# Two attentions in a vision tower: row halves of neighbouring score products, and value products two pairs at a time

## The diff under test

Two edits. In the causal attention a new function works out beforehand which `mx` unit is sent beside which `qk` unit, and gives it the other row half; each pair of `mx` units still has one unit on each half, so that only the order within a pair changes, and the reader of the maxima follows. In the first attention two pairs of key tiles go in one step, once the second of them is due; the seventeenth pair of a group goes alone.

```diff
         ahead = sent_before()
+
+        def opposite_halves():
+
+            beside, sent = [None] * MU, 0
+            for n in range(EU):
+                sent = max(sent, ahead[n] - 1)
+                if sent < ahead[n]:
+                    beside[sent] = n % 2
+                    sent += 1
+            y = []
+            for n in range(0, MU, 2):
+                first, second = beside[n], beside[n + 1]
+                h = 1 - first if first is not None else second if second is not None else 0
+                y += [h, 1 - h]
+            return y
+
+        maxima_half = opposite_halves()
...
# in mx(n, p) on TensorE and in reduce_max(n) on VectorE
-                kb, a, y = r // (2 * q_tiles(g)), r // 2 % q_tiles(g), n % 2
+                kb, a, y = r // (2 * q_tiles(g)), r // 2 % q_tiles(g), maxima_half[n]
...
# first attention
-                    if n >= g2 * NT + (A_FIRST if j2 == 0 else min(2 * j2, NT - 1) + A_PV):
-                        pv(g2, j2)
-                        next_pv += 1
+                    last = min(j2 + 1, NPAIR - 1)
+                    if n >= g2 * NT + (A_FIRST if j2 == 0 else min(2 * last, NT - 1) + A_PV):
+                        for j in range(j2, last + 1):
+                            pv(g2, j)
+                        next_pv += last + 1 - j2
```

## The computation

```python
# part 1, "first attention": no mask, one head of 64
q = jnp.einsum('bnd,ed->bne', x, Wq)
k = jnp.einsum('bnd,ed->bne', x, Wk)
sim = jnp.einsum('bid,bjd->bij', q, k) * scale
out = jnp.einsum('bij,bjd->bid', jax.nn.softmax(sim, axis=-1), x)
...
# part 2, "causal attention": 4 heads of 16, 2 key/value heads
scores = jnp.einsum('bhtd,bhsd->bhts', q, k) / jnp.sqrt(jnp.float32(HD))
scores = jnp.where(causal[None, None], scores, jnp.float32(-1e+30))
att = jax.nn.softmax(scores, axis=-1)
y = jnp.einsum('bhts,bhsd->bhtd', att, v)
```

## The kernel as it stood

| | |
|---|---|
| time before, median of 3 (lowest, highest) | 3135.28 us (3129.71, 3136.03) |
| the profiled execution: its time, its span | 3130.18 us, 3127.9 us |
| TensorE, VectorE, ScalarE busy, whole span | 81%, 63%, 47% |
| 650 to 750 us (first attention): TensorE, VectorE, ScalarE busy; granted clock | 100.00, 56.09, 52.07 us; 1.00 |
| 1350 to 1450 us (causal attention): the same | 99.43, 83.20, 66.59 us; 0.93 |
| 1650 to 1750 us (causal attention): the same | 99.96, 88.35, 54.16 us; 0.66 |
| 1250 to 2060 us: maxima of the causal attention on VectorE, busy; idle before them | 646.6 us in 1043; 142.4 us, of which 85.6 ended by a TensorE `mx` product |
| causal value products (8 instructions of one call), start to start of the next product | 0.56 us with 256 columns, 0.34 us with 128 |

### One profiled run, no edit

One profiled execution on the slowest core, in us unless ns is written; L12 is line 12 of the kernel. 1 busy time (PEld: TensorE's weight loads), 2 busy tenths in 40 slices (PEclk: granted clock), 3 DMA queues, 4 the chain that ended last, 5 costly groups with the idle time before them and its releaser, 6 DMA issues.

```text
span 3127.9 us, 50390 instructions
## 1 busy us (share of the span) xinstructions
PE 2541.7 (81%) x19151; PEld 1132.9 (36%) x19151; DVE 1974.9 (63%) x3649; ACT 1460.6 (47%) x2768; POOL 350.1 (11%) x358
## 2 busy tenths in 40 slices
PE   4269999999999659999999999998699993641350
PEld 1043444444444233444445443435344442231240
DVE  7646555555555485888878887733577778862014
ACT  3144555555555543667784787743444443120110
POOL 5400000000000020000000000000340000404426
PEclk8659999999999865999995999975699995855685
DMA  1300000000000000000000000000000000000313
GB/s 54 95 1 1 1 1 1 1 1 1 1 1 1 1 33 1 2 2 2 2 2 2 2 2 2 2 1 1 1 1 1 1 1 26 0 0 10 54 35 45
DMA packets 49561, 30.46 MB, mean 10 GB/s; under 512 B 43886, under 2 KB 45596, under 8 KB 48956
## 3 DMA queue, kind: packets, MB, share of 16 engines
q1 hardware_dynamic: 44332, 21.05, 2.6%
q0 software_dynamic: 5008, 6.40, 1.1%
HBM read 16.25 MB, written 12.13 MB: 9 GB/s over the span
## 4 chain that ended last, share of the span: by engine, by line
PE 71%; DVE 12%; POOL 7%; issue 5%; ACT 2%; DMA 1%; SPq 1%; POOLq 0%; DVEq 0%; ACTq 0%; PEldq 0%
PE PS L679 10%; PE PS L1996 10%; PE PS L1974 9%; PE PS L643 8%; PE PS L1984 7%; PE PS L662 7%; PE PS L1094 3%; PE PS L1067 3%; DVE A L866 2%; POOL A L2115 2%; PE PS L1072 2%; POOL XN L1725 2%; POOL expert_rows L1719 2%; PE PS L665 2%; PE PS L647 1%
## 5 line engine op out<-in xcount | busy, mean ns | idle before, releaser
L866 DVE TENSOR_REDUCE A<-PS 128x2 f32<-128x512 f32 (+1 forms) x1156 | 716.7, 669 | 209.3 <-PE PS L662 102.2
L782 ACT ACTIVATE A<-PS 128x512 f32<-128x512 f32 (+1 forms) x1220 | 615.9, 543 | 304.4 <-PE PS L643 178.8
L2300 DVE TENSOR_REDUCE A<-PS 128x1 f32<-128x384 f32 x726 | 398.8, 555 | 331.8 <-PE PS L1984 314.7
L2097 ACT ACTIVATE A<-PS,A 128x384 f32<-128x384 f32 x726 | 417.2, 581 | 350.1 <-PE PS L1974 328.7
L662 PE MATMUL PS<-A 48*128 48x256 f16 (+1 forms) x2312 | 487.9, 296 | 10.9 <-DVE A L866 7.6
L643 PE MATMUL PS<-A 50*128 50x256 f16 (+2 forms) x2440 | 459.8, 277 | 5.5 <-ACT A L782 4.1
L679 PE MATMUL PS<-A 128*17 128x256 f32 (+2 forms) x4880 | 382.1, 387 | 0.0
L1984 PE MATMUL PS<-A 128*128 128x384 f16 x1452 | 355.1, 329 | 1.4 <-ACT A L353 0.7
L1974 PE MATMUL PS<-A 128*128 128x384 f16 x1452 | 354.8, 329 | 0.0
L1996 PE MATMUL PS<-A,XN 128*64 128x384 f32 x1452 | 323.3, 511 | 0.0
L643 PEld LDWEIGHTS PS<-A 50*128 50x128 f16 x2440 | 186.2, 98 | 268.0 <-ACT A L782 187.6
(11 more groups left out here) (370 smaller groups left out, 2623.3 us busy)
## 6 DMA issues: line engine op xcount, KB each, us to landing
expert_rows<-zeros POOLq DMA_DIRECT2D x1, 3072.0 KB, 15.7
A<-expert_rows SPq DMA_DIRECT2D x4, 768.0 KB, 9.2
expert_outputs<-A SPq DMA_DIRECT2D x8, 320.0 KB
tokens_scratch<-A SPq DMA_DIRECT2D x1, 2048.0 KB, 6.7
A<-A SPq DMA_DIRECT2D x128, 1.0 KB
H<-tokens_scratch SPq DMA_DIRECT2D x2, 992.0 KB
A<-in_xpad SPq DMA_DIRECT2D x1, 1584.0 KB, 8.3
A<-in_f_w SPq DMA_DIRECT2D x2, 704.0 KB, 4.8
```

The costliest lines, as they stand in the source:

```text
L782: nc.scalar.activation(PB[:, t % SLOTS, 2 * y:2 * y + 2, lo:hi], s_[:, :, lo:hi], ACT.Exp, scale=1.0 / SS).then_inc(b_ex, 1)
L866: nc.vector.tensor_reduce(MXB[:, m % 2, k:k + 2, kb], s_[:, :, 0:w], AX.X, ALU.max).then_inc(b_s1f, 1)
L2097: nc.scalar.activation(PT[:, n % PTS, :], PS[:, n % 3, 0:GW], ACT.Exp, scale=msc[:, 3:4]).then_inc(a_ex, 1)
L2300: nc.vector.tensor_reduce(MX[:, gi % 2, u, jj:jj + 1], PS[:, 3 + n % 3, 0:GW], AX.X, ALU.max).then_inc(a_s1f, 1)
```

## Forecast, written ahead of the run

It took TensorE to bound the first attention and VectorE's maxima most of the causal attention. From 3135 us it took 37 for the first and 20 for the second, giving 3078 us, range 3050 to 3108.

## On the chip

The kernel now needs 2.8% less time.

The kernel takes 3047.68 us (median of 4 runs, 3038.32 to 3060.70) against 3135.66 us before. The ratio is 0.9723, with a 95% interval of 0.9681 to 0.9765, so the change saves about 87 us. The profiled execution took 3038.32 us, the lowest of the four; its span is 3036.1 us, 91.8 us less than the 3127.9 us before, so what is read from the profiles adds up to a little more than 87.

The account below looks back on a forecast made before the run.

Parts of the forecast that it names:

- the account of the first attention: First attention: TensorE sets the end; pairing value products saves eight seams in each of 22 groups, 37 us, all on the path.
- the causal term: Causal attention: opposite row halves save 15 us in lone catching-up units and a few more elsewhere, 20 us in all.
- the granted clock as a danger: Causal attention: TensorE, with shorter work between waits for VectorE, gets a tenth less clock, costing about 80 us; about 3160 us.
- The seam in the first attention: First attention: two pairs in a row save one leaving and one entering of the value products, about 0.21 us, 176 times.
- the leaving: First attention: leaving the value products costs about 0.12 us independent of columns, estimated from the causal value products.
- no new wait for an exponential buffer: First attention: the later first pair costs no buffer wait, as eight exponential buffers cover it.
- lone units: Causal attention, 34 groups, some four catching-up units each, half on the same half: 0.22 us gained on each of those, 15 us.
- VectorE bounds most of the stage: Causal attention: VectorE's maxima, about 0.61 us a unit, bound most of it; only its 142 us of idle time can shrink.
- The stretch at 0.66: Causal attention before the change: one stretch where TensorE was granted a clock of 0.66, cited as the sign of less clock.

## Looking back

### Why the prediction was too cautious

The prediction said 3078 us, at least 3050: 57 us saved, 37 in the first attention and 20 in the causal one. The kernel took 3047.68 us, 87 us less than before. The direction held, and so did the account of the first attention; both terms were too small, the second by more than half. The step that failed is the causal term: it let only a few units after each change of query group gain and took the granted clock as a danger only, which made 20 us, and the stage lost 48.9. The main cause of the outcome is divided almost evenly between the two edits: with two pairs of value products in a row alone the kernel was 41 us faster (ratio 0.9870), with the opposite row halves alone 52 us (0.9834), and in the profiles the first attention lost 43.3 us and the causal attention 48.9.

**The seam in the first attention: right, slightly undersized.** A seam is one passage of TensorE from score products to value products and back. The prediction took 0.09 us for entering the value products and 0.12 us for leaving them, the second from another kind of value product, and multiplied by the 176 seams saved. Measured, two pairs in a row hold TensorE 1.44 us instead of twice 0.80, and a period of two pairs is 4.15 us instead of 4.40. So a seam is worth 0.25 us, 0.16 of it in leaving (twice 0.80 less 1.44), and 176 x 0.25 = 44 us, close to the 43.3 that the stage lost. The term that was mis-sized is the leaving, 0.12 against 0.16. That no new wait for an exponential buffer would arise also held: the steady period lost the whole seam. The Trainium skill's page TensorEngine Tiling (Array Packing), section Tiling Modes, states that changing the tiling mode drains TensorE; the trace is in line with that, with 0.25 us for each change from full-width score products to half-width value products and back, but it cannot tell the change of mode from the change of type (f16 to f32) that comes with it.

**The halves in the causal attention: the mechanism right, the number of places wrong.** Here a `qk` unit (scores for the exponentials) and an `mx` unit (scores for the maxima) are sent side by side in 1072 places; both used the same half of TensorE's rows in 537 of them before and in 45 after. The prediction counted only lone units after a change of query group (one `qk` and one `mx` unit between two calls of value products), two of them on one half in each group at 0.22 us, 15 us, and added 5 for the rest. A lone unit did go from 0.54 us to 0.33. But the number of places where it matters was too low. One query group of 52 score units, with the granted clock at 1.00 in both (2.4 GHz), before and then after. The columns are the stretch; its length; the busy time of TensorE, its weight loads, VectorE, ScalarE and GpSimd; the granted clock is the third number from the right:

```profile
1475.20:1514.50 39.30, 38.88 (x449) 16.11 (x452) 34.78 (x62) 29.02 (x55) 0.00 (x0) 1.00 0.01 2
```

```profile
1399.20:1436.60 37.40, 36.68 (x448) 14.36 (x446) 34.47 (x62) 28.93 (x54) 0.00 (x0) 1.00 0.01 2
```

It lost 1.9 us where the prediction's 20 us over 34 groups made 0.6. VectorE's busy time is nearly the same, 34.78 and 34.47 us; what went is its idle time, 4.5 us before and 2.9 after. In steady steps, where VectorE's reductions follow each other without a gap (24 of them in 14.17 us, before and after), nothing changed: value products came every 1.20 us before and every 1.19 after.

```profile
1482.54 14.17 DVE L866 TENSOR_REDUCE A<-PS 128x2 f32<-128x512 f32 x24 [0.22 <-PE PS L662]
...
1485.40 0.63 PE L679 MATMUL PS<-A 128*17 128x256 f32 x8
1486.60 0.63 PE L679 MATMUL PS<-A 128*17 128x256 f32 x8
```

```profile
1405.58 14.17 DVE L883 TENSOR_REDUCE A<-PS 128x2 f32<-128x512 f32 x24
...
1408.44 0.62 PE L696 MATMUL PS<-A 128*17 128x256 f32 x8
1409.63 0.63 PE L696 MATMUL PS<-A 128*17 128x256 f32 x8
```

So the gain sits where TensorE has fallen behind and VectorE waits for it. Opposite halves in the first twelve units of each group alone saved 27 us with 135 neighbours turned, in all later units alone 13 us with 357. The statement that VectorE bounds most of the stage was right, and it fits that the 492 neighbours turned do not bring 0.2 us each.

**What the prediction did not count: the clock.** It priced the granted clock only as a danger: less clock as TensorE's work between waits gets shorter. The opposite happened. The mean granted clock of the causal stage went from 0.86 to 0.89 with opposite halves, and fell to 0.83 where nearly all neighbours were put on one half, which made the kernel 71 us slower. The stretch at 0.66 from which the danger was read is still there after the change (0.62 from 1550 to 1650 us); what changed most is the beginning of the stage. With the halves of only the first six query groups left as before, the clock came to its full level 50 us later and the kernel was 17 us slower than with all of them opposite. What a lower clock costs can be read from one query group of 60 score units that has the same number of instructions in three profiles. First the kernel before, then the one with only the value products changed, whose causal code is that of before, then the one with only the halves changed:

```profile
1755.40:1797.80 42.40, 42.37 (x496) 17.00 (x500) 35.23 (x62) 33.07 (x63) 0.00 (x0) 0.91 0.01 2
```

```profile
1711.30:1751.20 39.90, 39.45 (x496) 16.48 (x500) 35.03 (x62) 32.91 (x63) 0.00 (x0) 1.00 0.01 2
```

```profile
1716.20:1755.20 39.00, 38.55 (x496) 15.50 (x500) 34.95 (x62) 33.07 (x62) 0.00 (x0) 1.00 0.01 2
```

With the same code the group took 42.4 us at a mean clock of 0.91 and 39.9 at 1.00. A mean of 0.91 over 42.4 us is 7.6 us at the lower level, so one microsecond there cost about a third of one. Opposite halves took another 0.9 us off at the same full clock. By that price, the 70 us or so less at the lower level in the whole stage (270 to 200) would be worth some 23 us of the 48.9, as an estimate; the rest is direct. (At a mean clock of 0.86 the stage before spends 28% of its 966 us, about 270 us, at the lower of the two levels; at 0.89 the 917 us hold about 200.) No run held the clock fixed, so this division is not shown by an experiment of its own.

Two readings bear on it. The kernel before wanders by itself: in 19 runs of the same code the clock over the whole kernel lay between 0.842 and 0.826 and the time between 3123.89 and 3159.25 us, and a straight line through them costs about 20 us for each 0.01 of clock, which is again a third of a microsecond for each one at the lower level. With the halves alone changed the median clock was 0.8455 against 0.836, so some 19 us of its 52 would be the clock's, as an estimate. And where only the first or only the later units had opposite halves, the profiled stages had a mean clock of 0.86 and 0.85 and lost 11.4 and 7.5 us of 965.9. Taken together that is 19 us at no better clock, which would leave up to 30 to the clock; but the first of these was one of the slower of ten runs, so 19 is likely too little for the direct part.

That the gain came from the causal stage merely starting earlier is excluded: with the value products alone changed the stage began some 42 us earlier and took 965.9 us, as before.

### What to carry to other kernels

Where two kinds of products alternate on TensorE and each fills half of its rows, put neighbours on opposite halves; count the gain where TensorE has fallen behind and another engine waits for it, not in steady steps that the other engine paces. Put products of one shape together where buffers allow: here each change of shape and back was worth 0.25 us. When a stage shows the lower clock in part of its time, price a change of TensorE's order at both levels, in both directions.

### What was not expected of the hardware

The order of products alone, with the same number of them, moved the mean granted clock of the causal attention, a stage of about 1 ms, between 0.83, 0.86 and 0.89, in the order of how many neighbouring score units lay on one row half (1027, 537 and 45 of 1072). What in the order makes the clock fall or return was not tried. The kernel with all halves opposite and nothing else changed also varied least: its four runs lie between 3083.86 and 3087.72 us, while the seven of the kernel before on the same chip span 3129.83 to 3151.05. With so few runs that may be chance; the kernel with both edits spans 3038.32 to 3060.70.
